# One graph kernel: node network with the next block's first layer moved ahead and two places for z, gates with seven loads in flight

## Chip, cores, metric

One NeuronCore of one Trainium2 chip runs the whole program. The metric is the device time of one execution in microseconds (us). All data and all matmuls are in 32-bit floats. TensorE's clock has two levels here, 1.2 and 2.4 GHz; the profile calls the higher one 1.00 and the lower one 0.50.

## What is computed

A graph of 6,250 nodes with 256 features and 206,250 edges goes through two graph layers. Cut to what matters here:

```
# layer 0
e   = relu(edge_attr @ ee_w1 + ee_b1) @ ee_w2 + ee_b2
h   = (1 + eps) * x + segment_sum(x[src] + e, dst)
h   = relu(_ln(h @ w1 + b1) * g1 + be1)      # 256 -> 1024
h   = relu(_ln(h @ w2 + b2) * g2 + be2)      # 1024 -> 1024
x1  = _ln(x + relu(_ln(x + h @ w3 + b3) * bn_g + bn_b))
# layer 1
h   = batch_norm(x1);  a = [segment_sum(h @ W_in ..), segment_sum(h @ W_out ..)]
xi  = a @ W_x2i + b_x2i;  hh = h @ W_h2h
i   = sigmoid(xi_i + hh_i);  n = tanh(xi_n + hh_n)
out = _ln(x1 + n + i * (h - n))
```

## The kernel before

The nodes are padded to NB = 49 blocks of 128. The program runs stage after stage: preparation, the edge sums of layer 0, `node_network` (the rest of layer 0), `make_tables` and the edge sums of layer 1, and `gates`. Within a stage each engine has an instruction stream of its own, written by hand in a fixed order, and the streams meet at semaphores (`wait_ge`, `then_inc`). No planner orders anything: what stands earlier in an engine's stream is done earlier. `acc` is a table in SBUF with two halves of 256 numbers per node that lives through the whole program.

**The network** works on one block of 128 nodes at a time. Its steps for block b are these, each with the engine that does it:

- ScalarE copies the block's two sums to `sums` (`copy_sums`, line 1095).
- TensorE turns the edges' hidden sums by transposes (line 1013); ScalarE copies them to `hid_t` (line 1100). TensorE then forms the input with small matmuls, part of them a multiplication by the identity (lines 1018 and 1021); ScalarE copies it to `in_t` (line 1103). Both halves of this stand in one function before, `network_input` on TensorE and `copy_input` on ScalarE.
- Layer 0: TensorE multiplies by `w1` (`hidden_layer(b, 0)`, line 1037, 8 instructions). Layer 1: it multiplies by `w2` (`hidden_layer(b, 1)`, line 1037, 32 instructions).
- After either layer VectorE adds the bias out of PSUM into `z` in two halves (line 1186), takes the statistics (lines 1173 and 1176), waits for ScalarE's square root (`root`, line 1123), and normalises `z` (line 1180). TensorE turns `z` with 8 transposes (`turn_hidden`, line 1048); ScalarE applies gain, shift and relu while it copies them out (`activate`, line 1111, 8 instructions).
- Output: TensorE multiplies by `w3` (`output_layer`, line 1055), VectorE does two layer norms on 256 columns (`output`), TensorE turns the result `x1` (`turn_x1`, line 1062), ScalarE stores it (`store_x1`, line 1127) and issues the load of the next rows of x (`load_x`, line 1117).

Two blocks are interleaved in `body`. TensorE's order before is, for block b:

```
turn_hidden(b, 0); hidden_layer(b, 1); turn_x1(b - 1); network_input(b + 1)
turn_hidden(b, 1); hidden_layer(b + 1, 0); output_layer(b)
```

VectorE's is `hidden(b, 1)`, `hidden(b + 1, 0)`, `output(b)`. There is one `z`, used by both layers, and one pair of PSUM banks `ps_z` for both. ScalarE's order is `activate(b, 0)`, the copy of the next sums, the two roots of `output(b - 1)`, `store_x1`, `load_x`, the two copies of `copy_input(b + 1)`, the root for layer 1, `activate(b, 1)`, and the root for the next block's layer 0.

**The gates** work on one block at a time too, written out without a loop. SyncE loads two tiles for each block, `x1` (line 1892) and `h_t` (line 1893), into a ring of LOADS = 3 places; for block b it first waits for `mixed` of block b - 3. TensorE's `turn(b)` (lines 1907 and 1909, four transposes) fills place b % 3 of the PSUM ring `ps_t`; it waits for the loads and for `mixed` of block b - 3. Its order is turn(b + 1), then the 12 matmul instructions of block b (lines 1920, 1922 and 1926). ScalarE copies the turned sums (line 1938) and makes sigmoid and tanh (lines 1954 and 1955). VectorE's order is `add_bias(b + 1)` (line 1971), then `mix(b)` (lines 1976 to 1979), which ends with the increment of `mixed`, then the statistics; after each seventh block `normalise` scales seven blocks (line 1991), and SyncE's `store` (line 1885) writes them out.

Of the kernel before, what the change touches and what calls it, by code (L numbers as in the profile page):

```python
# [5 lines left out]
P = 128  # L6
ALU = mybir.AluOpType
ACT = mybir.ActivationFunctionType
# [9 lines left out]
C = 256  # L18
EC = 64
H = 1024  # L20
CC = C // P
HC = H // P
NB = -(-NODES // P)
# [918 lines left out]
def node_network(nc, a, dram, t):  # L942
# [4 lines left out]
    with ExitStack() as s:  # L947
# [13 lines left out]
        z = n.sb("z", [P, H])  # L961
# [45 lines left out]
        def _(pe):  # L1007
            def network_input(b):


                pe.wait_ge(sums_ready, b + 1)
                for c in range(CC):
                    mm = nc.tensor.transpose(ps_t[:, 0, c * P:(c + 1) * P], sums[:, C + c * P:C + (c + 1) * P], ident[:])
                mm.then_inc(hid_turned, 1)
                pe.wait_ge(hid_copied, b + 1)
                for c in range(CC):
                    target = ps_in[:, c * P:(c + 1) * P]
                    nc.tensor.matmul(target, sums[:, c * P:(c + 1) * P], ident[:], start=c == 0, stop=False,
                                     skip_group_check=True)
                    for k in range(CC):  # L1020
                        mm = nc.tensor.matmul(target, w_ee[:, k, c * P:(c + 1) * P], hid_t[:, k, :], start=False,
                                              stop=k == CC - 1, skip_group_check=True)
                mm.then_inc(in_summed, 1)
# [17 lines left out]
            def turn_hidden(b, layer):  # L1041
                pe.wait_ge(z_ready, b * 2 + layer + 1)
                for m in range(2):

                    pe.wait_ge(act_ready, (b * 2 + layer) * HC + m * (HC // 2) + 1)
                    for c in range(HC // 2):
                        k = m * (HC // 2) + c
                        mm = nc.tensor.transpose(ps_a[:, m, c * P:(c + 1) * P], z[:, k * P:(k + 1) * P], ident[:])
                    mm.then_inc(z_turned, 1)
# [15 lines left out]
            def body(b, first=False, last=False):  # L1065
                turn_hidden(b, 0)
                hidden_layer(b, 1)
                if not first:
                    turn_x1(b - 1)
                if not last:  # L1070
                    network_input(b + 1)
                turn_hidden(b, 1)
                if not last:
                    hidden_layer(b + 1, 0)
                output_layer(b)

            pe.wait_ge(loaded, 16 * LOADS)
            network_input(0)
# [9 lines left out]
        def _(act):  # L1088
# [9 lines left out]
            def copy_input(b):  # L1098
                act.wait_ge(hid_turned, b + 1)
                nc.scalar.activation(hid_t[:].rearrange("p c n -> p (c n)"), ps_t[:, 0, 0:C], ACT.Copy  # L1100
                                     ).then_inc(hid_copied, 1)
                act.wait_ge(in_summed, b + 1)
                nc.scalar.activation(in_t[:].rearrange("p c n -> p (c n)"), ps_in[:, 0:C], ACT.Copy
                                     ).then_inc(in_copied, 1)
# [25 lines left out]
            def body(b, first=False, last=False):  # L1130
                activate(b, 0)
                if not last:
                    act.wait_ge(in_summed, b + 1)
                    copy_sums(b + 1)
                if not first:
                    root(b * 4 - 1)
                    root(b * 4)
                    store_x1(b - 1)
                    load_x(b)
                if not last:  # L1140
                    copy_input(b + 1)
                root(b * 4 + 1)
                activate(b, 1)
                if not last:
                    root(b * 4 + 2)

            load_x(0)
            copy_sums(0)
            copy_input(0)
            act.wait_ge(eps_set, 1)  # L1150
            root(0)
            body(0, first=True)
            with act.Fori(1, NB - 1) as b:
                body(b)
            body(NB - 1, last=True)
# [5 lines left out]
        def _(v):  # L1161
# [20 lines left out]
            def hidden(b, layer):  # L1182
                number = b * 2 + layer
                for m in range(2):
                    v.wait_ge(z_summed, number * 2 + m + 1)
                    ins = v.tensor_tensor(z[:, m * 512:(m + 1) * 512], ps_z[:, m, :],  # L1186
# [4 lines left out]
                normed(z[:], z[:], b * 4 + 1 if layer else b * 4 - 2 if not isinstance(b, int) or b else 0  # L1191
# [655 lines left out]
def gates(nc, a, dram, t, out):  # L1847
# [4 lines left out]
    LOADS = 3  # L1852
    with ExitStack() as s:
# [12 lines left out]
        ps_t = n.ps("ps_t", [P, LOADS, 2, C])  # L1866
# [34 lines left out]
        def _(pe):  # L1901
            def turn(b):
                pe.wait_ge(loaded[b % LOADS], (b // LOADS) * 32 + 32)
                if b >= LOADS:
                    pe.wait_ge(mixed, b - LOADS + 1)
                for c in range(CC):
                    nc.tensor.transpose(ps_t[:, b % LOADS, 0, c * P:(c + 1) * P], acc[:, b, c * P:(c + 1) * P], ident[:])  # L1907
                for c in range(CC):
                    mm = nc.tensor.transpose(ps_t[:, b % LOADS, 1, c * P:(c + 1) * P], h_t[:, b % LOADS, c, :], ident[:])  # L1909
# [21 lines left out]
        def _(act):  # L1931
            act.preload_act_table(ACT.Sigmoid)

            def copy_sums(b):
# [3 lines left out]
                nc.scalar.activation(sums_t[:, b % 2].rearrange("p c n -> p (c n)"), ps_t[:, b % LOADS, 0, :], ACT.Copy  # L1938
# [22 lines left out]
        def _(v):  # L1961
# [11 lines left out]
            def mix(b):  # L1973
                v.wait_ge(gates_ready, b + 1)
                new, y = gate[:, b % 2, C:2 * C], acc[:, b, 0:C]
                then(v.tensor_tensor(y, ps_t[:, b % LOADS, 1, :], new, ALU.subtract))  # L1976
# [73 lines left out]
```

## Time and profile before

| what | value |
|---|---|
| median of 3 runs | 7180.24 us (7176.67 to 7199.97) |
| the profiled execution | 7177.84 us, its span 7176.1 us |
| TensorE matmul busy | 5909.5 us (82% of the span) |
| VectorE busy | 4908.5 us (68%) |
| ScalarE busy | 2271.5 us (32%) |
| network stage | from about 2504 to 3925 us of the span |
| gates stage | from about 6505 us to the end |

Times in rows are us from the span's start. PE is TensorE's matmuls, PEld its weight loads, DVE VectorE, ACT ScalarE, SPq SyncE's queue. In a row of the order of time, the first number is the start, the second the duration from the first to the end of the last of the xN instructions put together; the bracket says how long the engine had been idle and what released it. "out<-in" names the tiles. A 32-bit matmul has two records.

### The profile page before, as it was taken

The page shows a single profiled execution, that of the slowest core. Times are in us where ns is not written, and L with a number is a line of the kernel's source. Part 1 is how long each engine was busy: PE and PEld are TensorE (multiplying, and loading weights), DVE is VectorE, ACT ScalarE, POOL GpSimd, SP SyncE. Part 2 cuts the span into 40 slices and gives each one's busy share as a digit, 9 for nine tenths or more (in the row PEclk, how much of TensorE's full clock was granted, in tenths as well). Part 3 has the DMA queues.
Part 4 walks back from the last instruction along what each step waited for, and adds up shares of the span by engine and source line. Part 5 has one row for each costly group of instructions (what it writes and reads, how often), then busy time and mean ns, then how long its engine had stood idle before and what let it go on. Part 6 is the DMA issues. An engine that isn't in the chain of part 4 may idle for free. (4 is left out here: it accounts for less than half of the span.)

```text
span 7176.1 us, 107674 instructions
## 1 busy us (share of the span) xinstructions
PE 5909.5 (82%) x27431; PEld 3549.7 (49%) x27431; DVE 4908.5 (68%) x9899; ACT 2271.5 (32%) x4792; POOL 3446.2 (48%) x3259
## 2 busy tenths in 40 slices
PE   0888888888888788888887699999999999996665
PEld 0444444444444344445444366666666666663222
DVE  6889889998899734444444678787877777762222
ACT  1322223222232222223322044444444444441111
POOL 2777777777777500000000077777777777750000
PEclk9999999999999999999999799999999999997777
DMA  5888888888888700000001466565656565651001
GB/s 169 252 255 256 250 257 257 257 258 256 250 257 258 232 26 4 4 5 4 4 5 44 157 184 183 173 185 173 186 172 186 177 183 170 182 152 51 30 30 33
DMA packets 625565, 1106.48 MB, mean 154 GB/s; under 512 B 129764, under 2 KB 403367, under 8 KB 624935
## 3 DMA queue, kind: packets, MB, share of 16 engines
q0 software_dynamic: 207360, 637.22, 30.2%
q1 hardware_dynamic: 364118, 352.52, 15.5%
q10 hardware_dynamic: 53712, 112.61, 5.0%
q8 instruction: 129, 2.11, 0.1%
q14 instruction: 246, 2.01, 0.1%
HBM read 942.97 MB, written 159.03 MB: 154 GB/s over the span
## 5 line engine op out<-in xcount | busy, mean ns | idle before, releaser
L1510 POOL DMA_INDIRECT sum_rows<-feat_in,sum_index x1620 | 1750.6, 1081 | 2185.8 <-DMA sum_index<-in_src 1632.9
L544 POOL DMA_INDIRECT sum_terms<-x_plus_b,sum_index x1620 | 1666.5, 1029 | 643.2 <-issue 443.8
L1537 PE MATMUL sum_ps_out<-sum_part,sum_near 128*128 128x512 f32 (+1 forms) x2808 | 1266.4, 574 | 42.9 <-ACT sum_part L1618 30.7
L582 PE MATMUL sum_ps<-sum_terms,sum_hot 128*128 128x512 f32 x3240 | 999.8, 431 | 288.0 <-DMA sum_terms<-x_plus_b,sum_index 222.0
L1660 DVE SCALAR_TENSOR_TENSOR sum_rows<-sum_rows,sum_iw,sum_high 128x256 fp32r<-128x256 f32 x1620 | 672.8, 480 | 450.9 <-ACT sum_high L1610 449.7
L1610 ACT ACTIVATE sum_high<-sum_rows,sum_iw 128x256 fp32r<-128x256 f32 x1620 | 681.8, 496 | 857.9 <-DMA sum_rows<-feat_in,sum_index 824.1
L652 ACT ACTIVATE sum_terms<-sum_ps_h 128x512 fp32r<-128x512 f32 x812 | 485.7, 598 | 1443.3 <-PE sum_ps_h L567 1441.5
L582 PEld LDWEIGHTS sum_ps<-sum_terms,sum_hot 128*128 128x128 f32 x3240 | 569.1, 193 | 604.8 <-issue 274.3
L1527 PEld LDWEIGHTS sum_ps_part<-sum_right,sum_left 128*128 128x128 f32 x5292 | 681.6, 194 | 258.8 <-issue 149.2
L1527 PE MATMUL sum_ps_part<-sum_right,sum_left 128*128 128x128 f32 x5292 | 725.9, 279 | 87.3 <-DVE sum_right L1673 86.6
L1673 DVE TENSOR_SCALAR sum_right<-iota,sum_record 128x128 f32<-128x128 f32 x2646 | 755.1, 364 | 0.0
L727 DVE SCALAR_TENSOR_TENSOR sum_terms<-sum_ps_h,sum_terms 128x512 fp32r<-128x512 f32 x812 | 555.5, 686 | 222.1 <-ACT sum_terms L652 208.7
L1037 PE MATMUL net_ps_z<-net_w,net_act_t 128*128 128x512 f32 x1568 | 687.6, 596 | 5.7 <-ACT net_act_t L1111 0.4
L1537 PEld LDWEIGHTS sum_ps_out<-sum_part,sum_near 128*128 128x128 f32 x2808 | 475.5, 192 | 375.9 <-issue 314.2
L1618 ACT ACTIVATE sum_part<-sum_ps_part 128x512 f32<-128x512 f32 (+1 forms) x702 | 392.4, 564 | 517.2 <-PE sum_ps_part L1527 512.6
L1560 PE MATMUL sum_ps<-sum_high,sum_hot 128*128 128x256 f32 x1620 | 499.4, 343 | 9.0 <-DVE sum_rows L1660 9.0
L567 PE MATMUL sum_ps_h<-sum_w,sum_attr 64*128 64x256 f32 x3248 | 502.1, 388 | 0.0
L1186 DVE TENSOR_TENSOR net_z<-net_ps_z,net_bias 128x512 f32<-128x512 f32 x196 | 135.5, 692 | 515.7 <-PE net_ps_z L1037 509.4
L1670 DVE TENSOR_TENSOR sum_left<-iota,rec_at_sb 128x512 f32<-128x512 f32 (+1 forms) x702 | 457.7, 652 | 31.6 <-PE sum_ps_part L1527 27.5
L1037 PEld LDWEIGHTS net_ps_z<-net_w,net_act_t 128*128 128x128 f32 x1568 | 294.5, 190 | 369.8 <-issue 317.9
L777 DVE TENSOR_TENSOR sum_fields<-sum_oh_t,sum_ps_put 128x1250 bf16<-128x1250 bf16 x324 | 469.7, 1450 | 0.0
L1560 PE MATMUL sum_ps<-sum_rows,sum_hot 128*128 128x256 f32 x1620 | 404.6, 284 | 0.0
(226 smaller groups left out, 6845.6 us busy)
## 6 DMA issues: line engine op xcount, KB each, us to landing
hot<-sum_hot SPq DMA_DIRECT2D x162, 640.0 KB
sum_hot<-hot ACTq DMA_DIRECT2D x324, 320.0 KB
sum_near<-feat_out SPq DMA_DIRECT2D x702, 128.0 KB, 2.8
sum_attr<-in_edge_attr SPq DMA_DIRECT2D x324, 160.0 KB, 4.8
sum_terms<-x_plus_b,sum_index POOLq DMA_INDIRECT x1620
sum_rows<-feat_in,sum_index POOLq DMA_INDIRECT x1620
acc<-in_x SPq DMA_DIRECT2D x1, 6272.0 KB, 27.3
x_plus_b<-prep_high SPq DMA_DIRECT2D x7, 896.0 KB, 4.4
```

What stands on the lines that cost most here:

```text
L544: pool.indirect_dma_start(out=terms[:, r, j, 0, :, :].rearrange("p h c -> p (h c)"), out_offset=None, in_=dram["x_plus_b2"], in_offset=bas ...
L567: mm = nc.tensor.matmul(ps_h[:, u % 2, j, 0:C], attr[rows, k, at, :], w1[rows, :], start=False, stop=True)
L582: mm = nc.tensor.matmul(ps[:], hot[:, (u // RING) % 2, 2 * (u % RING) + j, :], terms[:, r, j, :, half, :].bitcast(F32R), start=v + j + hal ...
L727: v.scalar_tensor_tensor(out=terms[:, u % RING, :, 1, 1, :].bitcast(F32R), in0=ps_h[:, u % 2, :, 0:C], scalar=0.0, in1=terms[:, u % RING, ...
L1037: mm = nc.tensor.matmul(ps_z[:, m, :], x, w[:, c, m * 512:(m + 1) * 512], start=c == 0, stop=c == len(chunks) - 1)
L1510: pool.indirect_dma_start(out=rows[:, r, j, :], out_offset=None, in_=dram["feat_in"], in_offset=bass.IndirectOffsetOnAxis(ap=index[:, g // ...
L1527: mm = nc.tensor.matmul(ps_part[:, c % 2, b, :], left[:, c % 2, b, :], right[:, c % 2, b, :], start=b == 0, stop=b == size - 1, skip_group ...
L1537: mm = nc.tensor.matmul(ps_out[:, k, 0:size, :].rearrange("p j n -> p (j n)"), near[:, c % WIN, k * P:(k + 1) * P], part[:, c % 2, 0:size, ...
L1560: mm = nc.tensor.matmul(ps[:, (g // CHUNK_GROUPS) % 2, 0:C], hot[:, r, j, :].bitcast(F32R), rhs, start=at + j + half == 0, stop=at == CHUN ...
L1610: ins = nc.scalar.activation(high[:, r, j, :], rows[:, r, j, :], ACT.Copy, scale=iw[:, bass.ds(q * GT + j, 1)])
L1660: ins = v.scalar_tensor_tensor(out=rows[:, r, j, :].bitcast(F32R), in0=rows[:, r, j, :], scalar=iw[:, bass.ds(q * GT + j, 1)], in1=high[:, ...
L1673: ins = v.tensor_scalar(right[:, c % 2, b, :], iota[:], record[:, 0, c, b:b + 1], record[:, 1, c, b:b + 1], ALU.is_equal, ALU.mult)
```

## The change

In the network, `z` gets two places, one for each layer. TensorE turns the next block's sums right after `turn_hidden(b, 0)`, ahead of layer 1 of this block, and runs layer 0 of the next block right after that block's input, ahead of `turn_hidden(b, 1)`. ScalarE copies the turned sums right after `activate(b, 0)`, and copies the sums themselves one block earlier, behind `copy_input`. The last two blocks of ScalarE's stream are written out instead of one. In the gates the ring of `x1` and `h_t` gets SEED = 7 places, and the PSUM ring keeps 3 (TURNS); weights, matmuls and the order of the streams stay. The diff:

```diff
@@ -958,7 +958,7 @@
         sums = n.sb("sums", [P, 2 * C])
         hid_t = n.sb("hid_t", [P, CC, P])
         in_t = n.sb("in_t", [P, CC, P])
-        z = n.sb("z", [P, H])
+        z = n.sb("z", [P, 2, H])
         act_t = n.sb("act_t", [P, 2, HC, P])
         stats = n.sb("stats", [P, 2, 6])
         mv = n.sb("mv", [P, 2])
@@ -1005,13 +1005,13 @@
 
         @block.tensor
         def _(pe):
-            def network_input(b):
-
-
+            def turn_sums(b):
                 pe.wait_ge(sums_ready, b + 1)
                 for c in range(CC):
                     mm = nc.tensor.transpose(ps_t[:, 0, c * P:(c + 1) * P], sums[:, C + c * P:C + (c + 1) * P], ident[:])
                 mm.then_inc(hid_turned, 1)
+
+            def network_input(b):
                 pe.wait_ge(hid_copied, b + 1)
                 for c in range(CC):
                     target = ps_in[:, c * P:(c + 1) * P]
@@ -1045,7 +1045,7 @@
                     pe.wait_ge(act_ready, (b * 2 + layer) * HC + m * (HC // 2) + 1)
                     for c in range(HC // 2):
                         k = m * (HC // 2) + c
-                        mm = nc.tensor.transpose(ps_a[:, m, c * P:(c + 1) * P], z[:, k * P:(k + 1) * P], ident[:])
+                        mm = nc.tensor.transpose(ps_a[:, m, c * P:(c + 1) * P], z[:, layer, k * P:(k + 1) * P], ident[:])
                     mm.then_inc(z_turned, 1)
 
             def output_layer(b):
@@ -1064,17 +1064,19 @@
 
             def body(b, first=False, last=False):
                 turn_hidden(b, 0)
+                if not last:
+                    turn_sums(b + 1)
                 hidden_layer(b, 1)
                 if not first:
                     turn_x1(b - 1)
                 if not last:
                     network_input(b + 1)
+                    hidden_layer(b + 1, 0)
                 turn_hidden(b, 1)
-                if not last:
-                    hidden_layer(b + 1, 0)
                 output_layer(b)
 
             pe.wait_ge(loaded, 16 * LOADS)
+            turn_sums(0)
             network_input(0)
             hidden_layer(0, 0)
             pe.wait_ge(loaded_later, 16 * LATER_LOADS)
@@ -1095,10 +1097,12 @@
                 nc.scalar.activation(sums[:], acc[:, bass.ds(b, 1), :].rearrange("p b c -> p (b c)"),
                                      ACT.Copy).then_inc(sums_ready, 1)
 
-            def copy_input(b):
+            def copy_hidden(b):
                 act.wait_ge(hid_turned, b + 1)
                 nc.scalar.activation(hid_t[:].rearrange("p c n -> p (c n)"), ps_t[:, 0, 0:C], ACT.Copy
                                      ).then_inc(hid_copied, 1)
+
+            def copy_input(b):
                 act.wait_ge(in_summed, b + 1)
                 nc.scalar.activation(in_t[:].rearrange("p c n -> p (c n)"), ps_in[:, 0:C], ACT.Copy
                                      ).then_inc(in_copied, 1)
@@ -1127,32 +1131,36 @@
                 nc.scalar.activation(acc[:, bass.ds(b, 1), C:2 * C].rearrange("p b c -> p (b c)"), ps_x[:, 0:C],
                                      ACT.Copy).then_inc(x1_stored, 1)
 
-            def body(b, first=False, last=False):
+            def body(b, first=False, last=0):
                 activate(b, 0)
-                if not last:
-                    act.wait_ge(in_summed, b + 1)
-                    copy_sums(b + 1)
+                if last < 2:
+                    copy_hidden(b + 1)
                 if not first:
                     root(b * 4 - 1)
                     root(b * 4)
                     store_x1(b - 1)
                     load_x(b)
-                if not last:
+                if last < 2:
                     copy_input(b + 1)
+                if last < 1:
+                    copy_sums(b + 2)
                 root(b * 4 + 1)
                 activate(b, 1)
-                if not last:
+                if last < 2:
                     root(b * 4 + 2)
 
             load_x(0)
             copy_sums(0)
+            copy_hidden(0)
             copy_input(0)
+            copy_sums(1)
             act.wait_ge(eps_set, 1)
             root(0)
             body(0, first=True)
-            with act.Fori(1, NB - 1) as b:
+            with act.Fori(1, NB - 2) as b:
                 body(b)
-            body(NB - 1, last=True)
+            body(NB - 2, last=1)
+            body(NB - 1, last=2)
             root(NB * 4 - 2)
             root(NB * 4 - 1)
             store_x1(NB - 1)
@@ -1183,12 +1191,12 @@
                 number = b * 2 + layer
                 for m in range(2):
                     v.wait_ge(z_summed, number * 2 + m + 1)
-                    ins = v.tensor_tensor(z[:, m * 512:(m + 1) * 512], ps_z[:, m, :],
+                    ins = v.tensor_tensor(z[:, layer, m * 512:(m + 1) * 512], ps_z[:, m, :],
                                           bias[:, layer, m * 512:(m + 1) * 512], ALU.add)
                 ins.then_inc(z_read, 1)
                 v.wait_ge(z_read, number + 2)
 
-                normed(z[:], z[:], b * 4 + 1 if layer else b * 4 - 2 if not isinstance(b, int) or b else 0
+                normed(z[:, layer], z[:, layer], b * 4 + 1 if layer else b * 4 - 2 if not isinstance(b, int) or b else 0
                        ).then_inc(z_ready, 1)
 
             def output(b, last):
@@ -1849,7 +1857,7 @@
 
     acc, ident = t["acc"], t["ident"]
     KC = 2 * CC
-    LOADS = 3
+    LOADS, TURNS = SEED, 3
     with ExitStack() as s:
         n = Names(nc, "gates", s)
         w_x = n.sb("w_x", [P, KC, 2 * C])
@@ -1863,7 +1871,7 @@
         stats = n.sb("stats", [P, 6])
         mv, std, rstd = n.sb("mv", [P, NB, 2]), n.sb("std", [P, NB]), n.sb("rstd", [P, NB])
         eps = n.sb("eps", [P, 1])
-        ps_t = n.ps("ps_t", [P, LOADS, 2, C])
+        ps_t = n.ps("ps_t", [P, TURNS, 2, C])
         ps_g = n.ps("ps_g", [P, 2, 2 * C])
         weights, eps_set = n.sem("weights"), n.sem("eps_set")
         loaded = [n.sem(f"loaded{k}") for k in range(LOADS)]
@@ -1901,12 +1909,12 @@
         def _(pe):
             def turn(b):
                 pe.wait_ge(loaded[b % LOADS], (b // LOADS) * 32 + 32)
-                if b >= LOADS:
-                    pe.wait_ge(mixed, b - LOADS + 1)
+                if b >= TURNS:
+                    pe.wait_ge(mixed, b - TURNS + 1)
                 for c in range(CC):
-                    nc.tensor.transpose(ps_t[:, b % LOADS, 0, c * P:(c + 1) * P], acc[:, b, c * P:(c + 1) * P], ident[:])
+                    nc.tensor.transpose(ps_t[:, b % TURNS, 0, c * P:(c + 1) * P], acc[:, b, c * P:(c + 1) * P], ident[:])
                 for c in range(CC):
-                    mm = nc.tensor.transpose(ps_t[:, b % LOADS, 1, c * P:(c + 1) * P], h_t[:, b % LOADS, c, :], ident[:])
+                    mm = nc.tensor.transpose(ps_t[:, b % TURNS, 1, c * P:(c + 1) * P], h_t[:, b % LOADS, c, :], ident[:])
                 mm.then_inc(turned, 1)
 
             turn(0)
@@ -1935,7 +1943,7 @@
                 act.wait_ge(turned, b + 1)
                 if b >= 2:
                     act.wait_ge(multiplied, b - 1)
-                nc.scalar.activation(sums_t[:, b % 2].rearrange("p c n -> p (c n)"), ps_t[:, b % LOADS, 0, :], ACT.Copy
+                nc.scalar.activation(sums_t[:, b % 2].rearrange("p c n -> p (c n)"), ps_t[:, b % TURNS, 0, :], ACT.Copy
                                      ).then_inc(sums_ready, 1)
 
             def root(q):
@@ -1973,7 +1981,7 @@
             def mix(b):
                 v.wait_ge(gates_ready, b + 1)
                 new, y = gate[:, b % 2, C:2 * C], acc[:, b, 0:C]
-                then(v.tensor_tensor(y, ps_t[:, b % LOADS, 1, :], new, ALU.subtract))
+                then(v.tensor_tensor(y, ps_t[:, b % TURNS, 1, :], new, ALU.subtract))
                 then(v.tensor_tensor(y, y, gate[:, b % 2, 0:C], ALU.mult))
                 then(v.tensor_tensor(y, y, new, ALU.add))
                 then(v.tensor_tensor(y, y, x1[:, b % LOADS, :], ALU.add))
```

## Rows read from the trace of the kernel before

**Rows 1.** The page: busy time of the whole span, and the granted clock in 40 slices.
```profile
PE 5909.5 (82%) x27431; PEld 3549.7 (49%) x27431; DVE 4908.5 (68%) x9899; ACT 2271.5 (32%) x4792; POOL 3446.2 (48%) x3259
...
PEclk9999999999999999999999799999999999997777
```

**Rows 2.** Stretches, network and gates: length, busy us of each engine (instructions), clock, DMA.
```profile
2514.00:3908.00 1394.00, 1227.40 (x4272) 685.31 (x4272) 600.25 (x1353) 408.27 (x1162) 0.00 (x0) 1.00 0.02 7
...
6514.00:7163.00 649.00, 402.88 (x784) 183.89 (x784) 153.11 (x379) 70.55 (x163) 0.00 (x0) 0.75 0.09 28
```

**Rows 3.** Order of time, one block of the network, all engines.
```profile
3522.13 1.09 PE L1048 MATMUL net_ps_a<-ident,net_z 128*128 128x128 f32 x8 [0.52 <-DVE net_z L1180]
...
3523.32 14.00 PE L1037 MATMUL net_ps_z<-net_w,net_act_t 128*128 128x512 f32 x32
...
3525.57 0.67 ACT L1095 ACTIVATE net_sums<-acc 128x512 f32 x1
...
3537.16 0.38 PE L1062 MATMUL net_ps_x<-ident,net_x 128*128 128x128 f32 x2
...
3537.36 0.69 DVE L1186 TENSOR_TENSOR net_z<-net_ps_z,net_bias 128x512 f32<-128x512 f32 x1 [5.83 <-PE net_ps_z L1037]
...
3538.30 0.38 ACT L1100 ACTIVATE net_hid_t<-net_ps_t 128x256 f32<-128x256 f32 x1 [0.22 <-issue]
...
3538.74 0.49 PE L1018 MATMUL net_ps_in<-ident,net_sums 128*128 128x128 f32 x2 [0.97 <-ACT net_hid_t L1100]
...
3540.38 0.39 ACT L1103 ACTIVATE net_in_t<-net_ps_in 128x256 f32<-128x256 f32 x1 [1.69 <-PE net_ps_in L1021]
...
3542.12 1.09 PE L1048 MATMUL net_ps_a<-ident,net_z 128*128 128x128 f32 x8 [1.78 <-DVE net_z L1180]
3542.81 2.91 ACT L1111 ACTIVATE net_act_t<-net_ps_a,net_shift,net_gain 128x128 f32<-128x128 f32 x8 [1.87 <-PE net_ps_a L1048]
...
3543.05 3.60 PE L1037 MATMUL net_ps_z<-net_w,net_in_t 128*128 128x512 f32 x8
...
3546.48 3.62 PE L1055 MATMUL net_ps_y<-net_w,net_act_t 128*128 128x256 f32 x16
...
3546.68 0.69 DVE L1186 TENSOR_TENSOR net_z<-net_ps_z,net_bias 128x512 f32<-128x512 f32 x1 [1.02 <-PE net_ps_z L1037]
...
3549.14 0.30 ACT L1123 ACTIVATE net_std<-net_mv,net_eps 128x1 f32<-128x1 f32 x1 [3.42 <-DVEq L1177]
...
3550.61 1.09 PE L1048 MATMUL net_ps_a<-ident,net_z 128*128 128x128 f32 x8 [0.52 <-DVE net_z L1180]
```

**Rows 4.** Order of time, three places of the gates.
```profile
6522.68 0.38 PE L1907 MATMUL gates_ps_t<-ident,acc 128*128 128x128 f32 x2
...
6528.47 0.69 DVE L1971 TENSOR_TENSOR gates_pre<-gates_ps_g,gates_bias 128x512 f32<-128x512 f32 x1 [4.82 <-PE gates_ps_g L1926]
...
6875.14 0.69 PE L1907 MATMUL gates_ps_t<-ident,acc 128*128 128x128 f32 x2 [5.08 <-DMA gates_h_t<-hT]
...
6883.69 0.69 DVE L1971 TENSOR_TENSOR gates_pre<-gates_ps_g,gates_bias 128x512 f32<-128x512 f32 x1 [10.30 <-PE gates_ps_g L1926]
...
6886.18 0.32 SPq L1892 DMA_DIRECT2D gates_x<-x  x1
...
6888.76 0.69 PE L1907 MATMUL gates_ps_t<-ident,acc 128*128 128x128 f32 x2 [5.10 <-DMA gates_h_t<-hT]
...
7119.52 2.35 DVE L1991 TENSOR_SCALAR acc<-acc,gates_mv,gates_rstd 128x256 f32<-128x256 f32 x7
```

**Rows 5.** Order of time, one pause of TensorE in the edge sums of layer 0.
```profile
996.49 2.07 PE L582 MATMUL sum_ps<-sum_terms,sum_hot 128*128 128x512 f32 x4 [2.44 <-DMA sum_terms<-x_plus_b,sum_index]
```

**Rows 6.** Stretches of 8.3 us of those sums, each from a pause's start.
```profile
1290.90:1299.20 8.30, 5.46 (x24) 2.89 (x22) 6.38 (x8) 3.13 (x3) 6.82 (x5) 0.79 0.81 252
...
2076.50:2084.80 8.30, 5.84 (x34) 3.48 (x34) 8.27 (x11) 1.20 (x2) 6.16 (x7) 1.00 0.90 311
393.30:401.60 8.30, 5.83 (x18) 3.16 (x16) 6.19 (x8) 2.97 (x3) 6.79 (x5) 0.62 0.84 275
```

## The prediction, made before the changed kernel was run

> **What bounds the kernel now.** I read the page first, for where TensorE works and at which clock. It is busy 82% of the span; the reader is to see that the granted clock is near full nearly everywhere and falls to 7 tenths only in the last slices, which are the gates [rows 1]. Then I took the two stages that the diff touches as stretches [rows 2]. In the network the clock is 1.00, TensorE has 1227 of 1394 us, and no other engine has half: it is a TensorE stage with holes in it. In the gates every engine idles: TensorE has 403 of 649 us, at a mean clock of 0.75. That is a chain of waits, not a busy engine. The change is worth what it takes out of TensorE's holes in the first and out of the chain in the second. The order of time shows both.
>
> One block of the network takes 28.48 us, from one `turn_hidden(b, 0)` to the next, 3522.13 to 3550.61 [rows 3]. TensorE has three holes in it: 0.97 us until ScalarE has copied the turned sums, 1.78 us until z of layer 1 is normalised, 0.52 us until z of the next layer 0 is. Together 3.27 us, 157 us over 48 transitions between blocks.
>
> One block of the gates takes 6888.76 - 6875.14 = 13.62 us [rows 4]. TensorE turns, multiplies, and 8.55 us after the turn VectorE's `add_bias` begins; 2.49 us later `mix` has let go of the ring and SyncE issues the next loads; 2.58 us after that they are there and the next turn begins. TensorE paused 5.10 us. The turn for block b + 3 stands ahead of the matmuls of block b + 2, so these wait as well.
>
> **The network, step by step.** I put T = 0 at `turn_hidden(b, 0)` and lay the new order along it with the durations of [rows 3].
> - The sums of block b + 1 were copied a block earlier. Their two transposes now come behind the eight of z. Before they took 0.22 us (3537.16 to 3537.38 is what two cost). Layer 1 starts at +1.19 because it waits for ScalarE's first activation, so they fit under that wait; exposed they would cost 0.1 us.
> - Layer 1 to `turn_x1` is 13.84 us: +15.03. The input's matmuls follow 0.22 later, at +15.25, since `hid_t` was copied ten us before: the hole of 0.97 goes. ScalarE's copy to `in_t` follows 1.64 later (3538.74 to 3540.38), +16.89. It takes 0.39, and TensorE starts 0.06 after such a copy (3538.30 + 0.38 to 3538.74): layer 0 of the next block starts at +17.34. This is a new hole, of about half a microsecond. VectorE has read `ps_z` by then (add at +15.23, 0.69 long).
> - Layer 0 takes 3.43 (3543.05 to 3546.48): `turn_hidden(b, 1)` at +20.77. Is its z ready? The statistics need 2.46 from the add to the root (3546.68 to 3549.14): +17.69. ScalarE is held by the copy to `in_t` and then `copy_sums(b + 2)`, 0.67 us, until +17.95. Root to transposes is 1.47 (3549.14 to 3550.61): ready at +19.42, 1.35 before it is needed. So the hole of 1.78 goes, and the moved `copy_sums` costs nothing under that cover; without it, it would cost 0.26. This needs the second place of z, because VectorE may write the next layer 0 before z of layer 1 has been turned.
> - ScalarE's eight activations start 0.69 behind the transposes (3542.12 to 3542.81), +21.46, and take 2.91, to +24.37. `output_layer` starts at +21.96, behind the first of them, and needs 3.43: until +25.39.
> - What is late next: z of the next layer 0. Its add is at +20.97 and VectorE could have the root at +23.43, but the root is queued behind the activations until +24.37, or 24.21 as two operations on ScalarE overlap by 0.16 (2.75 from 3542.81's like to 3525.57's like). Plus 1.47: the next `turn_hidden` is at 25.7 to 25.85.
>
> The block takes about 25.75 us, 2.73 less. Times 48: **131 us**. The ends: if TensorE also waits where I saw cover (the 0.26, the 0.1 and half the slack), 2.2 a block, 106 us; if the root slips under, 3.1 a block, 149 us. The load of x moves by nothing that counts: it is issued behind `store_x1` as before and used some 9 us later. The peeled body and the sums copied at the start stand beside the first layer 0. First and last block keep their times.
>
> **The gates.** The turn of block b + 3 still waits for `mixed` of block b through the PSUM ring of three, so the chain add, mix, turn stays. What goes is the load in it, 2.58 us a block; the 2.49 us to SyncE's issue hold for TensorE's own wait on `mixed` as well. Loads now go out four blocks earlier. SyncE's `store` stands ahead of the load of the next block and waits for `normalise`, which holds that load for about one block; it has four blocks of slack. `normalise`, 2.35 us on VectorE [rows 4], lies in the time in which VectorE waits for the matmuls: after mix and statistics it ends some 6 us behind the add, and the next add is over 8 behind. Fourteen loads at the start instead of six may delay the first turns by 0 to 3 us; I take 1.
>
> The second effect is the clock. Where the matmuls come at the full clock, turn to add takes 6528.47 - 6522.68 = 5.79 us; in the steady block it takes 8.55, since the pause of 5.1 us lets the clock fall to half and it comes back in the middle of the block [rows 4]. The new pause is 5.10 - 2.58 = 2.52 us. With the clock full all the time the block would take 5.79 + 2.49 = 8.28 us; with the same half-clock part as now 8.55 + 2.49 = 11.04. Which of them? The nearest rows are pauses in the edge sums. One of 2.44 us there left the four matmuls behind it at 2.07 us [rows 5]; I found seven such pauses of like length that began at the full clock and looked at the 8.3 us from the start of each: four have a mean clock of 0.79, one 0.62 and two 1.00, one of each kind stands in [rows 6]. Their mean is 0.826, so 35% of 8.3 us, 2.9 us, was at half clock, and a TensorE that has work loses half of that, 1.45 us. I take it: 8.28 + 1.45 = 9.73 us a block, 3.89 less. Times 46 steady blocks: **179 us**. The ends within this case are a loss of 1.0 and 1.75 us (the last is the 0.79 each time): 165 to 200 us.
>
> **Sum.** 131 + 179 - 1 = 309 us off the profiled execution's 7177.84 us: about **6869 us**. The median of the runs is 2.4 us above that execution, which is nothing here. About 0.3%, 22 us, is what a measurement of this kernel can tell from no change.
>
> **The rivals.**
> - *The clock stays full in the gates* (7%): 8.28 us a block, 46 x 5.34 = 246 us instead of 179; 6802 us. For it: two of seven pauses left the clock at 1.00. Against it: five did not, and the pause comes 46 times. The Trainium skill (TensorE: Matmul & The Clock Gate, "Why this matters for your kernels") tells the author to avoid idle gaps of a length that the new pause stays below, and by that advice this would be the outcome. The trace speaks against it with the 2.44 us pause of [rows 5].
> - *The clock falls as long as it does now* (7%): 11.04 us a block, 46 x 2.58 = 119 us; 6929 us. For it: the 0.62 stretch. Against it: four of five falls were shorter.
> - *The network gives half* (7%): layer 0 delays layer 1's z, or ScalarE's order puts a root behind a wait that I have as covered; about 1.4 us a block, 65 us; 6935 us. For it: ScalarE is in the chain already, with a root behind eight activations. Against it: the slack of 1.35 us above.
> - *Slower*: TensorE's clock falls in the network (1%). The place is the stretch behind layer 1, with small matmuls, a hole of half a microsecond and no long matmul for 2.3 us. Before, the same place had small matmuls and holes of 0.97 and 1.78 us, and the stage's clock was 1.00 [rows 2]; that is why the chance is small. The price is half of every microsecond at half clock. With 48 blocks the change's 309 us are gone at 6.4 us lost a block, so at 13 of some 26 us at half clock; with all of it at half clock the time would be about 7178 - 309 + 48 x 24.7 = 8050 us.
> - *The ring does nothing* (1%): if `mixed` was the only wait that mattered and the load hidden anyway, only the network's 131 us come, 7047 us. The bracket of the turn names the load, 2.58 us behind its issue.
>
> **How the numbers follow.** The forecast has 77% with a range of its own of 6835 to 6905 (the network's 106 to 149 and the gates' 165 to 200 us). Reaching to both clock rivals' near sides, and to some mix of them with a smaller network gain, gives 6822 to 6922, which leaves less than two in ten outside. Every case but the slower one is faster by over 0.3%. I keep 98% for that, 1% for a result within 0.3% (both gains missing for reasons I don't see) and 1% for slower.
>
> **What would show it.** In the network: the block takes 25.75 us; no hole before the small matmuls of the input; one of about 0.5 us before layer 0; none before `turn_hidden(b, 1)`; 0.3 to 0.45 before `turn_hidden(b + 1, 0)`, released by VectorE behind a root that waited for ScalarE's activations; stage clock 1.00. In the gates: the turn is released by VectorE's `mixed` and not by a load; a pause of 2.5 us; a block of 8.3 us where the clock stays and near 10 where it falls; a mean near 9.7 and a stage some 180 us shorter. If the load still is what the turn waits for, or if the pause is 5 us, the reasoning on the ring is wrong. If the clock is 1.00 or near 0.75 in the gates, the clock term is. If the network's hole stands in front of `turn_hidden(b, 1)`, the slack was not there.

## The result, and the profile after it

The changed kernel takes 6886.02 us, the median of 4 runs (6879.43 to 6888.08), against 7178.45 us before (4 runs, 7170.40 to 7199.97). The ratio is 0.9587, with a 95% interval of 0.9565 to 0.9609. The profiled execution took 6888.08 us, its span is 6886.3 us. The forecast was 6869, the range 6822 to 6922.

The page of the changed kernel answers to [rows 1]: the busy times, and the granted clock in 40 slices.

```profile
PE 5864.0 (85%) x27431; PEld 3523.9 (51%) x27431; DVE 4913.4 (71%) x9899; ACT 2263.9 (33%) x4792; POOL 3446.3 (50%) x3259
...
PEclk9999999999999989999999799999999999999888
```

TensorE does the same 27431 matmuls, and the last slices show 8 tenths of the clock where they showed 7. The two stages as stretches answer to [rows 2]:

```profile
2507.00:3772.00 1265.00, 1224.68 (x4272) 686.52 (x4271) 606.86 (x1356) 401.73 (x1161) 0.00 (x0) 1.00 0.02 7
6394.80:6875.00 480.20, 356.24 (x784) 156.20 (x784) 154.92 (x383) 72.17 (x166) 0.00 (x0) 0.85 0.12 37
```

The network keeps its matmuls and its clock of 1.00 but has lost 129 us around them. The gates run at 0.85 in place of 0.75. One block of the network in order of time answers to [rows 3] (start, duration, engine, line; in the bracket the idle time and its releaser):

```profile
3497.06 1.09 PE L1048 MATMUL net_ps_a<-ident,net_z 128*128 128x128 f32 x8
...
3497.99 0.38 PE L1011 MATMUL net_ps_t<-ident,net_sums 128*128 128x128 f32 x2
...
3498.26 14.00 PE L1037 MATMUL net_ps_z<-net_w,net_act_t 128*128 128x512 f32 x32
...
3512.10 0.38 PE L1062 MATMUL net_ps_x<-ident,net_x 128*128 128x128 f32 x2
...
3512.32 0.39 PE L1018 MATMUL net_ps_in<-ident,net_sums 128*128 128x128 f32 x2
...
3513.86 0.38 ACT L1107 ACTIVATE net_in_t<-net_ps_in 128x256 f32<-128x256 f32 x1 [0.84 <-PE net_ps_in L1021]
3514.14 0.62 ACT L1097 ACTIVATE net_sums<-acc 128x512 f32 x1
...
3514.39 3.67 PE L1037 MATMUL net_ps_z<-net_w,net_in_t 128*128 128x512 f32 x8 [0.56 <-ACT net_in_t L1107]
...
3514.76 0.30 ACT L1127 ACTIVATE net_std<-net_mv,net_eps 128x1 f32<-128x1 f32 x1
...
3517.90 1.04 PE L1048 MATMUL net_ps_a<-ident,net_z 128*128 128x128 f32 x8
...
3518.53 2.90 ACT L1115 ACTIVATE net_act_t<-net_ps_a,net_shift,net_gain 128x128 f32<-128x128 f32 x8 [3.48 <-PE net_ps_a L1048]
...
3519.04 3.72 PE L1055 MATMUL net_ps_y<-net_w,net_act_t 128*128 128x256 f32 x16
...
3521.28 0.33 ACT L1127 ACTIVATE net_std<-net_mv,net_eps 128x1 f32<-128x1 f32 x1
...
3521.85 0.81 DVE L1188 TENSOR_SCALAR net_z<-net_z,net_mv,net_rstd 128x1024 f32<-128x1024 f32 x1
...
3522.79 0.43 PE L1048 MATMUL net_ps_a<-ident,net_z 128*128 128x128 f32 x2
```

A block takes 3522.79 - 3497.06 = 25.73 us, where it took 28.48. The input follows `turn_x1` with no wait, one hole of 0.56 us is left ahead of layer 0 (3514.39), `turn_hidden(b, 1)` at 3517.90 has no bracket: its z was there. The last root, at 3521.28, starts when the activations of 3518.53 let it, as forecast. Its z is normalised at 3521.85 + 0.81 = 3522.66, and the next turn starts at 3522.79. The forecast had a hole of 0.3 to 0.45 us in front of that turn, and none shows: the output layer of 3519.04 ends at 3522.76. (The view ends at 3523, so its last row counts two of the turn's eight transposes.)

The gates answer to [rows 4]. TensorE's order of time, three turns:

```profile
6411.77 0.41 PE L1915 MATMUL gates_ps_t<-ident,acc 128*128 128x128 f32 x2 [2.64 <-DVEq L1988]
...
6420.19 0.47 PE L1915 MATMUL gates_ps_t<-ident,acc 128*128 128x128 f32 x2 [2.64 <-DVEq L1988]
...
6420.89 3.34 PE L1928 MATMUL gates_ps_g<-gates_w_h,gates_h_t 128*128 128x512 f32 x4
6424.06 1.88 PE L1930 MATMUL gates_ps_g<-gates_w_x,acc 128*128 128x512 f32 x4
...
6430.31 0.41 PE L1915 MATMUL gates_ps_t<-ident,acc 128*128 128x128 f32 x2 [2.64 <-DVEq L1988]
```

And VectorE's two adds between them:

```profile
6417.59 0.69 DVE L1979 TENSOR_TENSOR gates_pre<-gates_ps_g,gates_bias 128x512 f32<-128x512 f32 x1 [5.12 <-PE gates_ps_g L1934]
...
6427.70 0.69 DVE L1979 TENSOR_TENSOR gates_pre<-gates_ps_g,gates_bias 128x512 f32<-128x512 f32 x1 [6.81 <-PE gates_ps_g L1934]
```

The reader is to see three things. The pause is 2.64 us and VectorE, not a load, ends it. The block from 6411.77 takes 8.42 us and the one from 6420.19 takes 10.12. And the second has its first four matmuls at 3.34 us and the next at 1.88 us: it began at half clock and came back. Of the 46 steady blocks, 39 take about 10.11 us, three 10.0 and four 8.42, by the starts of the adds; the mean is 9.96, where it was 13.67.

By stage, in us of each profiled execution, from the start of a stage's first instruction to the start of its last (the rest is the span less the two; the block is the usual one):

| kernel | span | network | its block | gates | their block | rest |
|---|---|---|---|---|---|---|
| before | 7176.1 | 1425.4 | 28.48 | 666.1 | 13.67 mean | 5084.6 |
| changed | 6886.3 | 1296.1 | 25.73 | 496.3 | 9.96 mean | 5093.9 |
| e1, network alone | 7044.9 | 1293.7 | 25.73 | 662.7 | 13.59 mean | 5088.5 |
| e2, gates alone | 7009.0 | 1426.5 | 28.48 | 494.7 | 9.96 mean | 5087.8 |
| e3, PSUM ring of 6 | 6665.7 | 1295.0 | 25.73 | 295.0 | 5.59 | 5075.7 |
| e6, filled pause | 6802.7 | 1294.9 | 25.73 | 422.3 | 8.36 | 5085.5 |
| e4, load ring of 4 | 6866.5 | 1296.2 | 25.73 | 496.4 | 9.96 mean | 5073.9 |
| e10, 3 loads, PSUM 6 | 7031.8 | 1294.4 | 25.73 | 663.7 | 13.60 mean | 5073.7 |
| e5, one z | 6917.5 | 1333.7 | 26.52 | 495.6 | as changed | 5088.2 |
| e11, old order | 6981.2 | 1406.9 | 27.66 | 495.4 | as changed | 5078.9 |
| e12, and copy behind | 6979.5 | 1408.5 | 27.66 | 496.3 | as changed | 5074.7 |
| e8, copy behind | 6882.4 | 1295.7 | 25.73 | 494.8 | as changed | 5091.9 |
| e9, both and two moves | 6675.4 | 1275.6 | 25.31 | 295.2 | 5.59 | 5104.6 |

### The profile page after: what moved, and what is told of

Read it like the earlier page. It is cut to its first block and busy times, and to the rows that moved or that the text cites. A ratio compares the mean times of both kernels' runs of the same rounds, so it can differ in the third digit from the quotient of the medians.

```text
span 6886.3 us, 107612 instructions
## 1 busy us (share of the span) xinstructions
PE 5864.0 (85%) x27431; PEld 3523.9 (51%) x27431; DVE 4913.4 (71%) x9899; ACT 2263.9 (33%) x4792; POOL 3446.3 (50%) x3259
```

## The experiments

**e1 and e2: each part alone.** The first has the gates of before, the second the network of before; no other line differs. What was expected:

> The network's part of the change alone; the gates are those of the kernel before. My theory: a block of the network takes 25.73 us as in the changed kernel (28.48 before), the network stage is about 129 us shorter, the gates stage keeps 666 us and its clock of 0.75, and the whole time is about 7178 - 130 = 7048 us. In the changed kernel the edge sums of layer 1 took 2415 us where they took 2399 before, although nothing in them is changed. If that is chance from execution to execution, this stage falls anywhere between 2395 and 2420 here. If the changed network causes it (rival), it is again near 2415, and the whole is 7064.

> The gates' part of the change alone; the network is that of the kernel before, 28.48 us a block. My theory: the gates stage falls from 666 to 496 us, with a pause of 2.64 us before each turn released by VectorE, blocks of 8.4 us where the clock stays and 10.1 where it falls; the whole is about 7178 - 170 = 7008 us. The two parts add up: 130 + 170 = 300, of which the changed kernel shows 292. The edge sums of layer 1 are at 2399 us if the network's change lengthened them, and anywhere between 2395 and 2420 if it was chance.

Measured: 7054.0 us (ratio 0.9822, 0.9787 to 0.9857) and 7006.6 us (0.9753, 0.9726 to 0.9781), against 7179.3. That is 125 and 173 us, 298 together, beside 292 of the whole change. The parts add up within the noise, since the interval of e1 alone is 50 us wide. By stage, the network is 132 us shorter in e1 and the gates 171 us in e2. The rest was 9 us longer in the changed kernel than before: the edge sums of layer 1 took 16 us more (2410 after 2394 us, from the start of their first instruction to that of their last), and the stages ahead of the network 8 us less. In e2, with the network of before, these sums took 2408 us, and in e10, with the changed network, 2393, so the changed network is not what lengthened them. Over the thirteen kernels of the table the rest lies between 5074 and 5105 us, and it sorts neither by network nor by gates. Chance from execution to execution is enough for those 9 us.

**e6: the pause filled.** Does the clock make the blocks of 10.1 us, or the chain of waits?

```diff
                 if b >= TURNS:
+                    for _ in range(2):
+                        nc.tensor.matmul(ps_fill[:], acc[:, b, C:C + P], w_x[:, 0, :], start=True, stop=True)
                     pe.wait_ge(mixed, b - TURNS + 1)
```

`ps_fill` is a PSUM tile of its own, 512 numbers wide; its line is left out here. Nobody reads it.

> The changed kernel, with two 128x512 matmuls whose result nobody reads put ahead of TensorE's wait for mixed in the gates, into a PSUM bank of their own (about 1.72 us in a pause of 2.64). My theory: the blocks of 10.1 us come from the clock that falls behind the pause; with the pause cut to 0.9 us the granted clock stays at 1.00, every steady block takes 8.4 us, the gates stage shrinks by some 70 us although TensorE has more to do, and the whole is about 6886 - 70 = 6816 us. The rival, that the clock is no matter and the 10.1 us are the length of the chain of waits: no gain, or up to 46 x 1.7 = 78 us more, 6886 to 6964 us.

Measured 6802.99 us (0.9479, 0.9457 to 0.9500). TensorE's order of time, the added matmuls at L1915 and the turns at L1918:

```profile
6599.74 1.88 PE L1915 MATMUL gates_ps_fill<-gates_w_x,acc 128*128 128x512 f32 x4
6602.46 0.44 PE L1918 MATMUL gates_ps_t<-ident,acc 128*128 128x128 f32 x2 [0.84 <-DVEq L1991]
...
6608.10 1.88 PE L1915 MATMUL gates_ps_fill<-gates_w_x,acc 128*128 128x512 f32 x4
6610.82 0.44 PE L1918 MATMUL gates_ps_t<-ident,acc 128*128 128x128 f32 x2 [0.84 <-DVEq L1991]
```

And the granted clock over the steady blocks, in the stretch's column behind the engines:

```profile
6400.00:6780.00 380.00, 341.61 (x911) 152.17 (x910) 148.35 (x370) 68.08 (x156) 0.00 (x0) 1.00 0.14 44
```

More work and a shorter stage: 422 in place of 496 us. The pause is 0.84 us, the clock 1.00, and every steady block takes 8.36 us. The chain is the same length; the 10.1 us were the clock's. It costs 9.96 - 8.36 = 1.6 us a block, 74 us.

**e3: six places in the PSUM ring.** `LOADS, TURNS = SEED, 6` in place of `SEED, 3`.

> The changed kernel with the PSUM ring of the gates at 6 places in place of 3 (TURNS = 6), all eight banks used. My theory: after the loads are out of it, what holds TensorE is the ring of three, since the turn of block b + 3 stands ahead of the matmuls of block b + 2 and waits for mixed of block b. With six places the wait is gone: no pause, clock 1.00, a block at TensorE's own 5.6 us, the gates about 200 us shorter (some 295 us), the whole about 6686 us. The rival, that the add, the mix and the sigmoid are a chain that bounds the block wherever the ring ends: still 8 us or more a block, so no more than 80 us gained, 6806 us or above.

Measured 6670.65 us (0.9302, 0.9277 to 0.9326). TensorE's order of time, turn, first matmuls, next turn:

```profile
6607.51 0.38 PE L1915 MATMUL gates_ps_t<-ident,acc 128*128 128x128 f32 x2
...
6607.95 1.88 PE L1928 MATMUL gates_ps_g<-gates_w_h,gates_h_t 128*128 128x512 f32 x4
...
6613.10 0.38 PE L1915 MATMUL gates_ps_t<-ident,acc 128*128 128x128 f32 x2
```

No bracket is left: a block is TensorE's own 5.59 us, the stage 295 us. So the chain through the PSUM ring was the bound of the changed gates, and the loads were not.

**e10 and e4: how deep must the load ring be?** `LOADS, TURNS = 3, 6` and `LOADS, TURNS = 4, 3`.

> The mirror of it: LOADS = 3 as before the change, and 6 places in the PSUM ring. My theory: the turn waits for a load that is issued only when the block three back is mixed, so the chain of before is whole and the PSUM ring gains nothing by itself: gates stage 666 us as before, blocks of 13.6 us, clock near 0.75. The rival, that the larger PSUM ring alone does what the run with 6 places showed: near 300 us.

> The changed kernel with 4 places in the ring of x1 and h_t in place of 7 (LOADS = 4), the PSUM ring still 3. My theory: one place more than the PSUM ring is all that is used, since the load for block b + 4 then goes out when block b is mixed and is wanted a whole block (8 us or more) later, against some 2.6 us to land. The gates stage stays at 496 us, give or take 3, and the turn is still released by VectorE. The rival, that seven places matter (SyncE's store holds the load behind it): the turn is released by a load again about once in seven blocks, and the stage is 10 us longer or more.

e10, one profiled execution: gates 663.7 us, as before the change. TensorE's turn and its first matmuls:

```profile
6608.40 0.69 PE L1915 MATMUL gates_ps_t<-ident,acc 128*128 128x128 f32 x2 [5.11 <-DMA gates_h_t<-hT]
...
6609.31 3.62 PE L1928 MATMUL gates_ps_g<-gates_w_h,gates_h_t 128*128 128x512 f32 x4
```

The bracket is that of [rows 4], 5.11 us on the load, with twice the PSUM places. A load ring of three holds the whole chain by itself, so the change had to lengthen it for anything to come. A PSUM ring of three holds the chain without the load: add, mix, turn. e4, likewise one: gates 496.4 us, the same as with seven. Beside a PSUM ring of three, four places in the load ring are enough.

**e5: one place for z.** VectorE waits for the layer before to be turned; the order is that of the changed kernel.

```diff
                     v.wait_ge(z_summed, number * 2 + m + 1)
+                    if m == 0 and (not isinstance(b, int) or number):
+                        v.wait_ge(z_turned, number * 2)
```

> The changed kernel with one place for z again: VectorE waits for the transposes of the layer before, ahead of each bias add. My theory: the add of the next layer 0 cannot begin until layer 1's z is turned, about 1.04 us after 3517.90 in the changed kernel's block, so its first half comes some 2.6 us later and its second half about 1.5 us later than now; 0.8 of that is hidden behind the eight activations, so a block takes 0.7 to 0.9 us more, 26.5 us, and the network stage about 38 us more, 1334 us. The rival, that the order alone is the gain and the second place of z costs nothing to leave out: 25.7 us, 1296 us.

One profiled execution, in order of time (two turns of `turn_hidden(b, 0)`, the adds and the root between them):

```profile
3507.77 1.09 PE L1048 MATMUL net_ps_a<-ident,net_z 128*128 128x128 f32 x8 [0.82 <-DVE net_z L1188]
...
3529.76 1.29 DVE L1196 TENSOR_TENSOR net_z<-net_ps_z,net_bias 128x512 f32<-128x512 f32 x2 [2.93 <-PE net_ps_a L1048]
...
3532.82 0.29 ACT L1127 ACTIVATE net_std<-net_mv,net_eps 128x1 f32<-128x1 f32 x1 [0.67 <-DVEq L1185]
...
3534.29 0.98 PE L1048 MATMUL net_ps_a<-ident,net_z 128*128 128x128 f32 x7 [0.81 <-DVE net_z L1188]
```

Block 3534.29 - 3507.77 = 26.52 us, stage 1333.7. Both adds come together at 3529.76 behind the transposes, and the root at 3532.82 waits for VectorE, no longer for the activations. The second z is worth 0.79 us of the 2.75, as expected.

**e11, e12, e8: the order of layer 0, and ScalarE's copy.** e11 puts layer 0 of the next block behind `turn_hidden(b, 1)` again; e12 also moves `copy_sums(b + 2)` behind `root(b * 4 + 1)`; e8 has that last move alone.

```diff
                     network_input(b + 1)
+                turn_hidden(b, 1)
+                if not last:
                     hidden_layer(b + 1, 0)
-                turn_hidden(b, 1)
```

> The changed kernel with one part undone: layer 0 of the next block stands behind turn_hidden(b, 1) again, as before the change; the early turn of the sums, the early copies and the two places of z stay. My theory: the hole of 0.97 us before the input is gone, but TensorE is then sooner at the wait for layer 1's z, which now is bound by ScalarE: its root stands behind copy_sums until 17.95 us into the block (0.26 later than VectorE asks for it), so turn_hidden(b, 1) comes at 19.42 in place of 19.98 and a block takes 28.48 - 0.56 = 27.9 us; network stage about 1398 us, hole before turn_hidden(b, 1) near 2.5 us. So the larger part of the 2.75 us is the order of layer 0. The rival, that each hole is worth its own length: 28.48 - 0.97 = 27.5 us, 1378 us.

> The same kernel as in the run before it, with ScalarE's copy of the sums behind the root of layer 1 in place of ahead of it. My theory: here the cover of that copy is gone (nothing stands on TensorE between the input and turn_hidden(b, 1)), so the 0.26 us that I priced show: 27.65 us a block, 12 us less in the stage, 1386 us. The rival, that the copy costs nothing in either place: 27.9 us, 1398 us.

> The changed kernel with only that copy moved behind the root of layer 1. My theory: layer 0's 3.43 us cover it, z of layer 1 is ready 1.3 us before TensorE wants it, and the block stays at 25.73 us, the stage at 1296 us. The rival: 0.26 us less, 1284 us.

One profiled execution each. e11, `turn_hidden(b, 1)`, the layer 0 behind it, and the next block's turn:

```profile
3516.62 1.09 PE L1048 MATMUL net_ps_a<-ident,net_z 128*128 128x128 f32 x8 [2.41 <-DVE net_z L1189]
3517.54 3.60 PE L1037 MATMUL net_ps_z<-net_w,net_in_t 128*128 128x512 f32 x8
...
3544.27 0.98 PE L1048 MATMUL net_ps_a<-ident,net_z 128*128 128x128 f32 x7 [2.40 <-DVE net_z L1189]
```

Each row's last number counts the records in the view; the last row's view ends one transpose early. The usual block is 27.65 us: the early sums alone give 0.83. That is neither the 0.56 that I had (with ScalarE's copy in the way) nor the hole's whole 0.97. e12's block is 27.66 us too: the copy costs nothing in either place, and in e8 nothing either (25.73). I had added durations on ScalarE end to end. The rows of the changed kernel show the overlap: the copy to `in_t` starts at 3513.86, the copy of the sums 0.28 later, the root 0.62 after that, 0.90 and not 1.06 in all, and the root is then at the time that VectorE asks for it.

But the stages, 1406.9 and 1408.5 us, are some 20 us longer than blocks of 27.66 make them. Ten of the 46 steady blocks take 29.35 us, in e11 and in e12 alike, which is 17 of these 20. The second block is one, and its turn and layer 0 look like this:

```profile
2591.94 1.09 PE L1048 MATMUL net_ps_a<-ident,net_z 128*128 128x128 f32 x8 [2.41 <-DVE net_z L1189]
2592.86 5.30 PE L1037 MATMUL net_ps_z<-net_w,net_in_t 128*128 128x512 f32 x8
```

The pause is the same 2.41 us, but the eight matmuls take 5.30 us in place of 3.60. The stretches of this block and of the next show the clock, 0.94 and 1.00:

```profile
2580.80:2610.10 29.30, 26.38 (x89) 14.64 (x88) 12.40 (x28) 8.42 (x24) 0.00 (x0) 0.94 0.02 4
2610.10:2637.80 27.70, 24.78 (x89) 14.05 (x88) 12.41 (x28) 8.42 (x24) 0.00 (x0) 1.00 0.01 5
```

The old order had pauses of 0.97 and 1.78 us; with the sums turned early they are one of 2.41 us, and in about one block of five the clock falls behind it, for 1.7 us. So the early turn alone gives 28.49 - 28.03 = 0.46 us a block on the mean of the steady blocks, and the new order of layer 0 the other 28.03 - 25.73 = 2.30, of which 0.79 hangs on the second z (e5). I had not expected the clock to fall here.

**e9: a version beyond the change.** Six PSUM places, the next layer 0's root after five of the eight activations, and `turn_x1` behind the input, with ScalarE's store and load behind its copy to `in_t`. The two places that matter most, with the rest left out:

```diff
                 hidden_layer(b, 1)
+                if not last:
+                    network_input(b + 1)
                 if not first:
                     turn_x1(b - 1)
                 if not last:
-                    network_input(b + 1)
                     hidden_layer(b + 1, 0)
...
                 for c in range(HC):
+                    if at is not None and c == 5:
+                        root(at)
```

> The changed kernel with 6 places in the PSUM ring and two moves in the network: the root of the next layer 0 after five of the eight activations in place of after all, and turn_x1 (and ScalarE's store and load) behind the input, where TensorE has a hole of 0.56 us. My theory: the root moves from 24.2 to about 23.5 us into the block, after which TensorE's output layer is the bound, 0.25 us less a block; the transposes of x1 fill the hole, 0.22 us less; a block takes 25.25 us, the network stage 23 us less, 1273 us; with the gates at about 295 us the whole is about 6670 - 23 = 6648 us. The rival, that the activations behind the root delay the output layer by as much as the root gains: 25.5 us or more a block, 6660 us or more.

Measured 6664.83 us (0.9281, 0.9259 to 0.9302). TensorE's order of time, turn to turn:

```profile
3504.39 1.04 PE L1048 MATMUL net_ps_a<-ident,net_z 128*128 128x128 f32 x8
...
3520.71 0.38 PE L1062 MATMUL net_ps_x<-ident,net_x 128*128 128x128 f32 x2
3521.44 3.67 PE L1037 MATMUL net_ps_z<-net_w,net_in_t 128*128 128x512 f32 x8 [0.35 <-ACT net_in_t L1108]
...
3529.70 1.04 PE L1048 MATMUL net_ps_a<-ident,net_z 128*128 128x128 f32 x8
```

A block takes 25.31 us, the stage 1275.6: 20 us less, 23 expected. The transposes of x1 at 3520.71 stand in the hole, which shrinks to 0.35, and the other 0.21 of the 0.42 us is left for the earlier root; no run has either move alone. The rival's block of 25.5 us did not come. On the whole time I had 6648 us, and 6664.83 lies where the rival had it, at 6660 or more. It does not stand clear of e3's 6670.65 either, since the two intervals overlap; the rest of its profile was the longest of the table. The gain of the two moves is shown in the stage, not in the total.

## Why the prediction was right, point by point

- *The network's new order.* Forecast 25.75 us a block, measured 25.73; 131 us forecast, 129.3 in the profile. The hole before the input is gone, the new one before layer 0 is 0.56 (about half a microsecond was forecast), `turn_hidden(b, 1)` waits for nothing, and the next root waits for the activations. e5 confirms the second z. One sign did not come: the hole of 0.3 to 0.45 us before the next `turn_hidden`. I had 3.43 us for the output layer, which is what layer 0 takes to the next start; its own row before says 3.62 [rows 3], and now it takes 3.72. TensorE is done at 3522.76 and z at 3522.66, almost together, so there is less left to gain at this place than I thought.
- *The price of the moved copy.* Wrong in its size: 0.26 us without its cover, and e12 measures none. It did not touch the sum, since I had it covered.
- *The load out of the gates' chain.* Right, and with e10 and e4 shown from both sides. The pause came out at 2.64 us in place of 2.52. VectorE's add to TensorE's turn takes 6420.19 - 6417.59 = 2.60 us, where I had put the 2.49 that SyncE needs; a block at full clock is 8.42 and not 8.28 us.
- *The clock.* The likeliest case came, mis-sized a little. The mean block is 9.96, forecast 9.73: 179 us forecast, 170 measured. Of these 0.23 us the longer chain is 0.14 and the clock 0.09. That the clock's term came so close is in part luck. I took 1.45 us a block from seven pauses, five of them with a fall, which makes 1.45 x 7 / 5 = 2.03 us a fall. In the gates 42 of 46 pauses had a fall, each worth 10.11 - 8.42 = 1.69 us, so 1.54 a block: I had the falls too seldom and too dear, and the two errors nearly cancel. Seven pauses between other matmuls were too few for either. e6 shows that the term itself is the clock.
- *The rest.* 289.8 us in the spans, against 309. Of the difference 8 are the gates (178 forecast with the 1 us at the start, 169.8 measured), 2 the network, and 9 the untouched stages, which the runs leave to chance.
- *The rivals.* The full clock is out (0.85 and not 1.00), and so is a fall as long as before. The Trainium skill's advice on idle gaps (TensorE: Matmul & The Clock Gate, "Why this matters for your kernels") doesn't warn of gaps as short as 2.64 us. By that advice the full clock, and 246 us, was the outcome. The measurement decides: pauses of 2.64 us brought the clock down in 42 of 46 blocks, and pauses of 2.41 us in 10 of 46 (e11). The network did not give half, and its clock did not fall.

## What to carry to other kernels

When a ring is lengthened, look for the next ring through which the same wait runs: here loads and PSUM places both ended at `mixed`, the change freed one, and freeing the second (one number) gave another 215 us. Price a pause of TensorE of two or three microseconds twice, once for its length and once for the clock behind it; two holes merged into one can bring in a clock cost that they did not have apart. And lay the new order along a time line with starts, not only with durations: on ScalarE the durations overlap.

## What the runs showed of the hardware that was not expected

Filling a pause of 2.64 us with two useless matmuls made the gates 74 us shorter (e6). Behind a pause of 2.41 us, with small matmuls ahead of it, the clock fell in about one block of five (e11); behind 2.64 us with long matmuls ahead in nine of ten; behind 0.84 us in none. Untouched stages of 5.1 ms differed by up to 31 us between profiled executions of these kernels, the network's stage between its equal versions by 2.5 (1293.7 to 1296.2).
